# Counting edges on TensorE: addresses in bytes, block numbers loaded between the products of h, and key one-hots laid out number by number

## The chip, the cores and the metric

The kernel runs on one core of one Trainium2 chip. The metric is the time of one execution on the device in microseconds. Engines are named as the profile names them: PE is TensorE (PEld its weight loads), DVE is VectorE, ACT is ScalarE, POOL is GpSimd, SP is SyncE, and a q behind a name (PEldq, POOLq) means its sequencer.

## What is computed

Four layers of a graph network on 1024 tokens of width 512, with 16384 edges whose destinations come sorted. Only the first layer is touched. Its part of the reference:

```python
h = x @ W + b
adj = jnp.zeros((N, N)).at[row, col].set(1.0)
adj = adj.at[col, row].set(1.0) + jnp.eye(N)
adj = adj / jnp.maximum(adj.sum(axis=1, keepdims=True), 1.0)
out = diffusion_weights[0] * h
cur = h
for i in range(3):
    cur = adj @ cur
    out = out + diffusion_weights[i + 1] * cur
return relu(out)
```

A routed layer of 64 experts, a mean over neighbours (which uses the edge counts again) and a routed layer of 8 experts follow.

## The kernel before

The whole program is written out engine by engine, with semaphores by hand, so the order on each engine is the order of the code.

**Start.** SP loads x, the edge pairs and W, then issues the zero stores into slot_in, slot_out, sorted_in and sorted_out (their semaphore is zeroed). DVE normalises x, PE transposes it, ACT evacuates. Edges are sorted by destination, so a chunk of 128 edges falls into one block of 16 destinations, but for a few. DVE and PE count "violations" of what the scheme assumes. POOL loads that number (L456), branches on it (L457), in the bad case sorts all edges anew, and then in either case raises edges_final (L527). DVE waits for edges_final (L808) before its second edges_to_float and the small operations behind it; with them PE makes the columns of edges (L1223 to L1226: transposes and small products, raising cols_done), and DVE copies them out (L826 to L830). The last copy is words: 32 integers, each the block numbers of four chunks, 6 bits each (words_ready, L831).

**h.** PE computes h in eight products (tiles) of four matmuls of 128x512 (L1217) into four banks; the edge columns stand behind product 0. DVE evacuates each tile (L855). A tile from the fifth on waits for the evacuation four before it.

**Counting (L1233 to L1271).** Destinations form 64 blocks of 16, sources two halves of four numbers by 128. For each half h, PSUM as a whole (8 banks) is 64 slots of 64 columns: block b, and in it a column for each pair of destination in the block and source number in the half. Each chunk of 128 edges is one matmul: stationary the one-hot of the source within 128 (oh_lo, 128x128), moving the one-hot of the key (oh_key, 128x64), added into the slot of the chunk's block. heads(h) does the same for the first edges of each block that stand in another block's chunk: 64 matmuls in fixed slots, which also open the banks. chunks has 128 matmuls, in four batches of 32. Its slot comes from a register: block_numbers loads 16 words with one TENSOR_LOAD (L1248) ahead of batches 0 and 2 of each half, and each chunk works out its block from its word (L1241). As built, that is one register instruction ("FUSED_REGOPS" in the trace) of four operations for the numbers 0 and 3 of a word (modulo or divide, times 64, times 4, plus the base), of five (divide and modulo) for 1 and 2.

**One-hots.** DVE makes them with one TENSOR_TENSOR is_equal each of iota (fp16) against an edge's value (fp32, repeated along the inner run, L838): heads_lo twice, heads_key(0), then lo and key batches in turn; key batches are 32x64 numbers. They stand between the evacuations of h.

**Around.** Before heads(0), PE waits for banks_free, which DVE raises behind evacuation 7 of h. At the end of a half (m_done) ACT evacuates the even banks and DVE the odd ones (evac_back); each then raises banks_free once. Half 1 follows, then transposes of the counts (L1281), the sums and signs on DVE and ACT, and three steps of products S x cur on PE (L1303). DVE evacuates a step's eight tiles with three operations each (L921 to L923), after a wait for zeroed (L915), and PE starts step 1 when all eight are done.

Of the kernel before, what the change touches and what calls it, by code (L numbers as in the profile page):

```python
# [5 lines left out]
ALU = mybir.AluOpType  # L6
# [5 lines left out]
I32 = mybir.dt.int32  # L12
U32 = mybir.dt.uint32
X = mybir.AxisListType.X

P = 128
# [6 lines left out]
NB = 64  # L23
BN = N // NB
HS = NT // 2
KB = BN * HS
BATCH = 32
NBATCH = EC // BATCH
PACK = 4
# [24 lines left out]
def build(nc, x, pairs, w0, b0, dw, rwT, rbias, sgT, suT, sdT, we0, wc, wn, b1, gwT, we1, sw1T, sw2T, out):  # L54
# [7 lines left out]
    with ExitStack() as ctx:  # L62
# [3 lines left out]
        def sem(name):  # L66
            return ctx.enter_context(nc.semaphore(name))
# [74 lines left out]
        key_words = (ring_words[:, 2048:6144], xnT_words)  # L142
        oh_key = [w.bitcast(BF16).rearrange("p (c n) -> p c n", c=EC) for w in key_words]
        hd_lo = heads_mem[:, 0:4096].bitcast(BF16).rearrange("p (b n) -> p b n", b=NB)
        hd_key = [heads_mem[:, 4096 + 2048 * h:6144 + 2048 * h].bitcast(BF16).rearrange("p (b n) -> p b n", b=NB) for h in range(2)]
        backT = [back0[:], cur1_lo[:].rearrange("p i d -> p (i d)").rearrange("p (b n) -> p b n", b=HS)]
# [3 lines left out]
        blk = zone[:, 16768:16896]  # L150
        edge_f = zone[:, 16896:17280].rearrange("p (t c) -> p t c", t=3)
        hi_f = zone[:, 17280:17408]
# [5 lines left out]
        on_chunk = zone[:, 18144:18208]  # L158
        edge_x = zone[:, 18208:18400].rearrange("p (t b) -> p t b", t=3)
        small = zone[:, 18400:18408]  # L160
# [64 lines left out]
        oh_ready = sem("oh_ready")  # L225
        banks_free = sem("banks_free")
        m_done, m_evac_a, m_evac_v = sem("m_done"), sem("m_evac_a"), sem("m_evac_v")
# [196 lines left out]
        def _(pool):  # L424
            steps = [0]

            def link(ins):

                steps[0] += 1
                ins.then_inc(pool_step, 1)  # L430
                pool.wait_ge(pool_step, steps[0])
# [24 lines left out]
            bad = pool.value_load(viol[0:1, 0:1], min_val=0, max_val=NE)  # L456
            with pool.If(bad > 0):  # L457
                gs = [0]
# [67 lines left out]
                sort_by(P)  # L526
            pool.sem_inc(edges_final, 1)  # L527

# [70 lines left out]
        def _(sc):  # L599
# [20 lines left out]

            def evac_back(h):
                sc.wait_ge(m_done, h + 1)
                for b in range(0, NT, 2):
                    copy(backT[h][:, :, b * P:(b + 1) * P], ps[:, b, :].rearrange("p (n s) -> p s n", s=HS)).then_inc(m_evac_a, 1)
                sc.wait_ge(m_evac_a, (h + 1) * NT // 2)
                sc.sem_inc(banks_free, 1)
# [5 lines left out]
            evac_back(1)  # L632

# [111 lines left out]
        def _(ve):  # L745
# [79 lines left out]
            ve.wait_ge(cols_done, 1)  # L825
            v.tensor_copy(edge_f, ps[:, 5, 0:3 * P].rearrange("p (t c) -> p t c", t=3))  # L826
            v.tensor_copy(edge_x[:, 0, :], ps[:, 6, 0:NB])
            for h in range(2):
                v.scalar_tensor_tensor(edge_x[:, 1 + h, :], iota[:, 0:NB], -float(KB), ps[:, 6, (1 + h) * NB:(2 + h) * NB], ALU.mult, ALU.add)
            link(v.tensor_copy(words[:], ps[0:1, 6, 3 * NB:3 * NB + EC // PACK]))  # L830
# [10 lines left out]
            def heads_lo(lo, hi):  # L841
                onehots(hd_lo[:, lo:hi, :], edge_x[:, 0, lo:hi], 0)

            def heads_key(h):
                onehots(hd_key[h][:, 1:NB, :], edge_x[:, 1 + h, 1:NB], h * HS)

            def chunks_lo(j):
                onehots(oh_lo[:, j * BATCH:(j + 1) * BATCH, :], edge_f[:, 0, j * BATCH:(j + 1) * BATCH], 0)

            def chunks_key(h, j):  # L850
                onehots(oh_key[h][:, j * BATCH:(j + 1) * BATCH, :], edge_f[:, 1 + h, j * BATCH:(j + 1) * BATCH], h * HS)

# [3 lines left out]

            def evac_back(h):
                ve.wait_ge(m_done, h + 1)
                for b in range(1, NT, 2):
                    v.tensor_copy(backT[h][:, :, b * P:(b + 1) * P], ps[:, b, :].rearrange("p (n s) -> p s n", s=HS)).then_inc(m_evac_v, 1)  # L860
                ve.wait_ge(m_evac_v, (h + 1) * NT // 2)
                ve.sem_inc(banks_free, 1)

# [13 lines left out]
            evacuate_h(7)  # L877
            ve.wait_ge(h_evac, NT)
            ve.sem_inc(banks_free, 1)
# [6 lines left out]
            evac_back(0)  # L886
# [3 lines left out]
            evac_back(1)  # L890

# [295 lines left out]
        def _(pe):  # L1187
# [20 lines left out]
            for i in range(NT):  # L1208
                transpose_rows(0, i)
            pe.wait_ge(ld_w0, 16)  # L1210
# [17 lines left out]
            slots = ps[:].rearrange("p b n -> p (b n)").rearrange("p (b n) -> p b n", n=KB)  # L1228

            def outer(o, lo, key, first):  # L1230
                return t_.matmul(o, lo, key, start=first, stop=False, skip_group_check=True)  # L1231

            def heads(h):  # L1233

                outer(slots[:, 0, :], zerob, iota[:, 0:KB], True)
                for b in range(1, NB):
                    outer(slots[:, b, :], hd_lo[:, b, :], hd_key[h][:, b, :], b % (NB // NT) == 0)

            def chunks(h, j, loaded):
# [5 lines left out]
            def block_numbers(j):  # L1245

                n = 2 * BATCH // PACK
                _, loaded = nc.values_load_multi_w_load_instructions(  # L1248
                    words[0:1, j // 2 * n:(j // 2 + 1) * n], engines=[mybir.EngineType.PE], min_val=0, max_val=NB ** PACK - 1,
                    skip_runtime_bounds_check_because="four block numbers of 6 bits, each a shifted destination under 1024")  # L1250
                return loaded

            pe.wait_ge(words_ready, 1)
            pe.wait_ge(banks_free, 1)
            pe.wait_ge(oh_ready, 3)
            heads(0)
            for j in range(NBATCH):
                pe.wait_ge(oh_ready, 3 + 2 * (j + 1))
                if j % 2 == 0:
                    loaded = block_numbers(j)  # L1260
                last = chunks(0, j, loaded)
            last.then_inc(m_done, 1)
            pe.wait_ge(banks_free, 3)
            pe.wait_ge(oh_ready, 4 + 2 * NBATCH)
            heads(1)
            for j in range(NBATCH):
                pe.wait_ge(oh_ready, 4 + 2 * NBATCH + j + 1)
                if j % 2 == 0:
                    loaded = block_numbers(j)
                last = chunks(1, j, loaded)  # L1270
            last.then_inc(m_done, 1)  # L1271

            pe.wait_ge(m_evac_a, NT)
            pe.wait_ge(m_evac_v, NT)
            for a in range(NT):
# [325 lines left out]
```

## Time and profile before

| | |
|---|---|
| runs | 1050.84 us median of 3 (1048.99 to 1058.47) |
| profiled execution | 1053.11 us, its span 1051.5 us |
| PE busy | 908.5 us, 86% of the span |
| DVE busy | 408.5 us, 39% |
| ACT, POOL busy | 141.4 us (13%), 206.9 us (20%) |
| mean granted TensorE clock | 0.922 of full speed |
| PE L1231 in the chain that ended last | 4% of the span |

The span runs from the first to the last instruction; the profiled execution's own time is 1.6 us more. "issue" is time in which an engine waited for nothing that the profile shows; the sequencer's own records tell what it did there. A granted clock of 1.00 is 2.4 GHz, of 0.50 is 1.2 GHz.

### The profile page before, as it was taken

To read this page: it belongs to the slowest core of one execution; us is meant where nothing else is said; L and a number is where in the kernel's file an instruction comes from. 1 tells how busy PE (TensorE), PEld (TensorE's weight loads), DVE (VectorE), ACT (ScalarE), POOL (GpSimd) and SP (SyncE) were. 2 spreads that over 40 slices of the span, in tenths; PEclk is the share of its full clock that TensorE was granted. 3 is DMA by queue.
4 is the path that set the end of the run, shared out by engine and by line. 5 is a ranking of instruction groups with operands and counts; after the bars stand their busy time and mean duration, and the time that the engine had idled before them with its cause. 6 is when DMAs were issued, how large, how long until landed. Compare 5 with 4: busy or idle time off the path is not lost.

```text
span 1051.5 us, 15720 instructions
## 1 busy us (share of the span) xinstructions
PE 908.5 (86%) x4785; PEld 611.8 (58%) x4786; DVE 408.5 (39%) x739; ACT 141.4 (13%) x289; POOL 206.9 (20%) x272
## 2 busy tenths in 40 slices
PE   4967779999899897999999899899837889999991
PEld 2434377877444464776766675667523338747870
DVE  5996075466851221212122212121216875332112
ACT  2102050002100011111111111111111111111110
POOL 1000000000376011111112112111237850020003
PEclk9965559999999899999999999999987999899996
DMA  9999950023344268987789979997946530067965
GB/s 323 395 386 387 384 195 22 1 80 132 118 189 169 66 237 312 373 313 272 245 290 355 389 273 325 347 388 260 345 151 177 163 101 1 1 235 268 365 232 180
DMA packets 74322, 248.21 MB, mean 236 GB/s; under 512 B 13071, under 2 KB 13711, under 8 KB 64416
## 3 DMA queue, kind: packets, MB, share of 16 engines
q1 hardware_dynamic: 53584, 200.08, 52.3%
q0 software_dynamic: 18816, 44.05, 12.5%
q10 hardware_dynamic: 1872, 3.41, 0.8%
q8 instruction: 32, 0.52, 0.2%
q14 instruction: 18, 0.15, 0.0%
HBM read 164.94 MB, written 83.36 MB: 236 GB/s over the span
## 4 chain that ended last, share of the span: by engine, by line
PE 72%; DVE 11%; DMA 8%; issue 6%; POOL 1%; ACT 1%; POOLq 0%; SPq 0%; ACTq 0%; DVEq 0%
PE ps L1191 60%; PE ps L1231 4%; PE ps L1374 4%; DMA ring<-in_we 2%; DMA zone<-sorted_in 2%; DVE xres L1106 2%; DVE zone L838 2%; PE ps L1376 1%; PE ps L1281 1%; DVE heads_mem L838 1%; DMA zone<-slot_out,gki 1%; PE ps L1202 1%; DMA zone<-in_we 1%; DVE ring L838 1%; DMA xres<-in_x 1%
## 5 line engine op out<-in xcount | busy, mean ns | idle before, releaser
L1191 PE MATMUL ps<-zone 128*128 128x128 f32 (+4 forms) x1198 | 218.7, 368 | 29.8 <-DVE zone L800 14.8
L1191 PEld LDWEIGHTS ps<-zone 128*128 128x128 f32 (+1 forms) x1198 | 146.2, 176 | 87.3 <-issue 74.0
L542 POOL DMA_DIRECT2D slot_out<-xnT x128 | 73.7, 576 | 365.1 <-ACT xnT L601 358.4
L1191 PE MATMUL ps<-ring,zone 128*64 128x256 f32 (+1 forms) x568 | 104.5, 432 | 8.2 <-issue 7.2
L1033 DVE TENSOR_TENSOR zone<-zone,ps 128x256 f32<-128x256 f32 (+1 forms) x49 | 23.0, 470 | 223.0 <-ACT zone L669 223.0
L1191 PE MATMUL ps<-zone,ring 128*128 128x128 f32 (+1 forms) x704 | 100.5, 303 | 3.8 <-DMA ring<-in_we 2.9
L535 POOL DMA_INDIRECT slot_in<-xn,dki x48 | 47.3, 985 | 283.9 <-issue 283.9
L1191 PEld LDWEIGHTS ps<-zone,ring 128*128 128x128 f32 x704 | 97.3, 197 | 7.6 <-issue 7.3
L1022 DVE COPY zone<-ps 128x512 f32<-128x512 f32 (+1 forms) x77 | 58.0, 753 | 86.3 <-PE ps L1374 45.0
L1191 PE MATMUL ps<-cur_hi,S 128*128 128x512 f32 x192 | 77.6, 404 | 9.9 <-issue 5.3
L601 ACT ACTIVATE xnT<-ps 128x512 f32<-128x512 f32 (+1 forms) x109 | 59.2, 543 | 179.2 <-PE ps L1191 119.5
L1191 PE MATMUL ps<-cur_lo,S 128*128 128x512 f32 x192 | 76.6, 399 | 0.0
L1191 PEld LDWEIGHTS ps<-ring,zone 128*64 128x64 f32 (+1 forms) x568 | 47.6, 149 | 47.2 <-issue 34.8
L1191 PE MATMUL ps<-xnT,zone 128*128 128x512 f32 x160 | 72.0, 608 | 0.0
L1191 PE MATMUL ps<-zone,xnT 128*128 128x512 f32 x128 | 61.5, 637 | 5.5 <-ACT xnT L601 5.5
L1374 PE MATMUL ps<-ident,zone 128*128 128x128 f32 (+1 forms) x308 | 56.8, 278 | 10.4 <-issue 4.0
L1374 PEld LDWEIGHTS ps<-ident,zone 128*128 128x128 f32 (+1 forms) x308 | 33.3, 141 | 43.8 <-issue 37.0
L578 POOL DMA_INDIRECT zone<-slot_out,gki x48 | 54.0, 1126 | 18.2 <-issue 9.9
L669 ACT ACTIVATE zone<-ps 128x256 f32<-128x256 f32 (+1 forms) x49 | 20.7, 423 | 248.7 <-PE ps L1191 248.7
L1191 PEld LDWEIGHTS ps<-xnT,zone 128*128 128x128 f32 x160 | 30.8, 195 | 36.7 <-issue 36.5
L1106 DVE SCALAR_TENSOR_TENSOR xres<-zone,gk,xres 128x512 f32<-128x512 f32 x48 | 39.2, 816 | 23.8 <-DMA zone<-slot_out,gki 20.7
L1191 PEld LDWEIGHTS ps<-cur_hi,S 128*128 128x128 f32 x192 | 37.2, 194 | 18.7 <-issue 5.5
(229 smaller groups left out, 892.7 us busy)
## 6 DMA issues: line engine op xcount, KB each, us to landing
ring<-in_we SPq DMA_DIRECT2D x39, 1536.0 KB, 8.7
zone<-in_we SPq DMA_DIRECT2D x32, 1536.0 KB, 8.9
slot_in<-zone SPq DMA_DIRECT2D x1, 24576.0 KB, 68.7
slot_out<-zone SPq DMA_DIRECT2D x1, 16384.0 KB, 110.8
zone<-slot_in SPq DMA_DIRECT2D x36, 256.0 KB, 7.5
spare<-in_we SPq DMA_DIRECT2D x6, 1536.0 KB, 8.0
slot_out<-xnT POOLq DMA_DIRECT2D x54, 128.0 KB, 6.4
zone<-slot_in SPq DMA_DIRECT2D x46, 128.0 KB, 7.4
```

The source lines that it names most:

```text
L535: pool.indirect_dma_start(slot_in, bass.IndirectOffsetOnAxis(dki[:, k, i:i + 1], 0), xn[:, i, :], None, bounds_check=SLOTS - 1, oob_is_err ...
L542: pool.dma_start(rows_, src).then_inc(o_stored[u], 16)
L578: pool.indirect_dma_start(gathered(j), None, slot_out, bass.IndirectOffsetOnAxis(gki[:, k, i:i + 1], 0), bounds_check=SLOTS - 1, oob_is_er ...
L601: return nc.scalar.activation(o, i, ACT.Copy)
L669: nc.scalar.activation(sil[:, u, :].rearrange("p (f n) -> p f n", f=KF)[:, :, 0:n], ps[:, 2 * u, 0:KF * CAP].rearrange("p (f n) -> p f n", ...
L838: v.tensor_tensor(o, iota[:, first_value:first_value + width].unsqueeze(1).broadcast_to([P, n, width]), values.unsqueeze(2).broadcast_to([ ...
L1022: v.tensor_copy(xT[:, u, :].rearrange("p (b k n) -> p b k n", b=2, k=2)[:, :, :, 0:n], ps[:, 4:6, 0:2 * CAP].rearrange("p b (k n) -> p b k ...
L1033: v.tensor_tensor(act[:, u, :, 0:n], sil[:, u, :].rearrange("p (f n) -> p f n", f=KF)[:, :, 0:n], ps[:, 2 * u + 1, 0:KF * CAP].rearrange(" ...
L1106: v.scalar_tensor_tensor(xres[:, i, :], gathered(j), gk[:, k, i:i + 1], xres[:, i, :], ALU.mult, ALU.add).then_inc(gat_used, 1)
L1191: return t_.matmul(o, l, r, start=start, stop=stop)
L1231: return t_.matmul(o, lo, key, start=first, stop=False, skip_group_check=True)
L1374: last = t_.transpose(ps[:, 4 + k // 2, o:o + first], xg[u][0:first, k * P:(k + 1) * P], ident[0:first, 0:first])
```

## The change

Five things are changed, all in the edge counting.

1. POOL's branch is turned round: without violations it raises edges_final at once, and the sort stands in the else part.
2. The words are loaded in four loads of 8, behind products 1 to 4 of h, into 32 registers that both halves use. Half 0 then works out addresses as before; half 1 uses other formulas, and reuses the address registers of number 1 of the first 16 words.
3. The slot's offset is taken in bytes (256 a block), one multiplication less. In half 1 the numbers 0 and 3 are masked with an AND. As built that AND is an instruction of its own ahead of the fused one.
4. Key one-hots are laid out as (batch, number, chunk), in fp16 values against a table steps16 (made by POOL), chunk innermost. A chunk's moving operand then takes every 32nd number. heads_key becomes two batches of 32 blocks.
5. banks_free is gone: heads(0) waits for h_evac itself, heads(1) for the evacuations; ACT evacuates banks 0 to 4 of half 0 and DVE banks 5 to 7, and key batch (1, 0) stands ahead of DVE's part.

```diff
+            pool.iota(steps16, pattern=[[1, KB + HS], [0, BATCH]], base=0, channel_multiplier=0, allow_small_or_imprecise_dtypes=True)
...
-            with pool.If(bad > 0):
+            with pool.If(bad < 1):
+                pool.sem_inc(edges_final, 1)
+            with pool.Else():
...
-            pool.sem_inc(edges_final, 1)
+                pool.sem_inc(edges_final, 1)
...
+            def keys(o, values, h):
+
+                v.tensor_tensor(o, values.unsqueeze(1).broadcast_to([P, KB, BATCH]), steps16[:, h * HS:h * HS + KB, :], ALU.is_equal).then_inc(oh_ready, 1)
...
             def heads_key(h):
-                onehots(hd_key[h][:, 1:NB, :], edge_x[:, 1 + h, 1:NB], h * HS)
+                for j in range(NB // BATCH):
+                    keys(hd_key[h][:, j], head_key[:, h, j * BATCH:(j + 1) * BATCH], h)
...
             heads_key(1)
-            for j in range(NBATCH):
+            chunks_key(1, 0)
+            evac_back(0, range(AB, NT))
+            for j in range(1, NBATCH):
                 chunks_key(1, j)
-            evac_back(0)
...
+                if 1 <= i <= LOADS:
+
+                    if i == 1:
+                        pe.wait_ge(words_ready, 1)
+                    loaded += block_numbers(i - 1)
...
+            def block_of(c, h):
+
+                word, i = loaded[c // PACK], c % PACK
+                if h == 0 or (i == 1 and c < PACK * KEPT):
+                    return (word // NB ** i) % NB
+                if i in (0, PACK - 1):
+                    return (word & (NB - 1) * NB ** i) // NB ** i
+                return (word % NB ** (i + 1)) // NB ** i
+
+            def chunks(h, j):
                 for c in range(j * BATCH, (j + 1) * BATCH):
-                    block_ = (loaded[c % (2 * BATCH) // PACK] // NB ** (c % PACK)) % NB
-                    last = outer(slots[:, bass.ds(block_, 1), :].rearrange("p o n -> p (o n)"), oh_lo[:, c, :], oh_key[h][:, c, :], False)
+                    slot = slot_bytes[:, bass.ds(block_of(c, h) * (4 * KB), 4 * KB)].bitcast(F32)
+                    last = outer(slot, oh_lo[:, c, :], oh_key[h][:, c // BATCH, :, c % BATCH], False)
```

How the instructions stand. On PE, from product 1 of h (ps<-ring,xnT, four matmuls each) to the first chunk; before:

```order
L1191 MATMUL ps<-ring,xnT 128x512 [waits tr_evac]
L1191 MATMUL ps<-ring,xnT 128x512 x3
L1191 MATMUL ps<-ring,xnT 128x512 [waits tr_evac]
L1191 MATMUL ps<-ring,xnT 128x512 x3
...
L1231 MATMUL ps<-iota,zone 128x64 [waits oh_ready,banks_free,words_ready]
L1231 MATMUL ps<-heads_mem 128x64 x63
L1248 TENSOR_LOAD words [waits oh_ready]
L1231 ISA
L1231 MATMUL ps<-ring,zone 128x64
```

The same place with the change:

```order
L1201 MATMUL ps<-ring,xnT 128x512 [waits tr_evac]
L1201 MATMUL ps<-ring,xnT 128x512 x3
L1226 TENSOR_LOAD words [waits words_ready]
L1201 MATMUL ps<-ring,xnT 128x512 [waits tr_evac]
L1201 MATMUL ps<-ring,xnT 128x512 x3
L1226 TENSOR_LOAD words
...
L1259 MATMUL ps<-iota,zone 128x64 [waits oh_ready,h_evac]
L1259 MATMUL ps<-heads_mem 128x64 x63
L1259 ISA [waits oh_ready]
L1259 MATMUL ps<-ring,zone 128x64
```

The load left the place between the heads (ps<-heads_mem) and the chunks, and the loads stand between products. ISA is the fused register instruction.

On PE at the start of half 1 with the change; before, each matmul of a chunk had one ISA ahead of it, as above:

```order
L1259 MATMUL ps<-heads_mem 128x64 x63
L1259 REGISTER_ALU [waits oh_ready]
L1259 ISA
L1259 MATMUL ps<-xnT,zone 128x64 x2
L1259 ISA
L1259 MATMUL ps<-xnT,zone 128x64
L1259 REGISTER_ALU
L1259 ISA
L1259 MATMUL ps<-xnT,zone 128x64
```

These are the chunks 0 to 3: number 0 has an AND ahead of its fused instruction, number 1 (the second matmul of x2) has none at all, number 3 has an AND again.

On POOL, behind the load of the count; before:

```order
L456 TENSOR_LOAD viol [waits viol_ready]
L456 ISA x2
L457 COMPARE_AND_BRANCH
L473 CAST zone<-pair_i 128x128
L476 TENSOR_SCALAR zone<-zone 128x128 [waits g_step]
```

With the change:

```order
L462 TENSOR_LOAD viol [waits viol_ready]
L462 ISA x2
L463 COMPARE_AND_BRANCH
L463 UNCONDITIONAL_BRANCH
L481 CAST zone<-pair_i 128x128
```

The sort (from the CAST on) followed the branch, and edges_final came behind it; now the raising of edges_final (not shown in such rows) stands between the two branches.

## Rows read from the trace of the kernel before

**Rows 1.** The page: span and instructions, and the chain that ended last by engine.

```profile
span 1051.5 us, 15720 instructions
PE 72%; DVE 11%; DMA 8%; issue 6%; POOL 1%; ACT 1%; POOLq 0%; SPq 0%; ACTq 0%; DVEq 0%
```

**Rows 2.** Chain of waits, 14 to 60 us: start us, us, what.

```profile
18.32 5.72 issue
```

**Rows 3.** Timeline of PE, 0 to 120 us: start, us, instruction, [idle before <-releaser].

```profile
22.21 3.60 PE L1191 MATMUL ps<-ring,xnT 128*128 128x512 f32 x8
27.47 0.55 PE L1223 MATMUL ps<-ident,zone 128*128 128x128 f32 x3 [1.66 <-DVE zone L823]
28.71 24.30 PE L1191 MATMUL ps<-ring,xnT 128*128 128x512 f32 x56
54.58 0.19 PE L1231 MATMUL ps<-iota,zone 128*128 128x64 f16 x1 [1.57 <-issue]
59.92 13.04 PE L1231 MATMUL ps<-ring,zone 128*128 128x64 bf16 x64 [3.31 <-issue]
115.53 13.05 PE L1231 MATMUL ps<-xnT,zone 128*128 128x64 bf16 x64 [3.86 <-issue]
```

**Rows 4.** Timeline of DVE, 24 to 55 us.

```profile
24.17 0.29 DVE L783 CAST zone<-pair_i 128x256 f32<-128x256 int32 x1 [5.52 <-POOLq L527]
29.68 0.17 DVE L830 CAST words<-ps 1x32 int32<-1x32 f32 x1
53.14 1.28 DVE L855 TENSOR_TENSOR xn<-ps,b0b 128x512 f32<-128x512 f32 x2
```

**Rows 5.** PE's sequencer, by line: ns min/median/max, first and last start us.

```profile
L1248 PEldq TENSOR_LOAD <-words x4: 3667/3760/3862, 55.9 to 111.5; - x4
L1255 PEldq EVENT_SEMAPHORE  x1: 8865/8865/8865, 45.7 to 45.7; - x1
L1231 PEldq FUSED_REGOPS  x1: 137/137/137, 60.7 to 60.7; - x1
L1231 PEldq FUSED_REGOPS  x1: 94/94/94, 61.1 to 61.1; - x1
L257 PEldq TENSOR_LOAD <-size_words x16: 302/313/880, 353.2 to 750.2; - x16
L1367 PEldq FUSED_REGOPS  x14: 47/48/52, 389.7 to 727.3; - x14
L1367 PEldq ALU_OP  x14: 36/36/36, 400.9 to 740.5; - x14
L290 PEldq COMPARE_BRANCH  x246: 67/204/3379, 354.0 to 771.7; - x123
```

**Rows 6.** Groups of DVE by form, 0 to 135 us: busy us, mean ns.

```profile
L838 DVE TENSOR_TENSOR zone<-iota,zone 128x4096 bf16<-128x4096 f16 x4 | 17.7, 4418 | 0.1
L838 DVE TENSOR_TENSOR ring<-iota,zone 128x2048 bf16<-128x2048 f16 x4 | 9.1, 2282 | 0.0
L783 DVE CAST zone<-pair_i 128x256 f32<-128x256 int32 x2 | 0.6, 290 | 5.5 <-POOLq L527 5.5
L786 DVE CAST zone<-zone 128x128 f32<-128x128 int32 x2 | 0.5, 227 | 0.1
```

**Rows 7.** Windows of PE: stretch, its us, PE busy (x), PEclk, DMA share, GB/s.

```profile
54.50:56.70 2.20, 2.03 (x64) 1.00 1.03 387
92.30:95.95 3.65, 3.55 (x64) 0.53 1.03 384
135.00:139.20 4.20, 4.20 (x22) 0.50 0.73 278
139.20:145.00 5.80, 5.80 (x28) 0.50 0.00 0
```

**Rows 8.** Timeline at the end of half 0.

```profile
89.75 2.07 ACT L601 ACTIVATE back<-ps 128x512 fp32r<-128x512 f32 x4 [34.66 <-PE ps L1231]
```

**Rows 9.** Timeline of DVE in step 0, its eighth evacuation.

```profile
181.36 0.75 DVE L921 TENSOR_SCALAR cur_hi<-ps,rsum 128x512 fp32r<-128x512 f32 x1 [1.43 <-PE ps L1191]
```

More of the change, by code:

```diff
@@ L27 @@
 BATCH = 32
+AB = 5
+KEPT = 16
 NBATCH = EC // BATCH
@@ L619, in _, with evac_back @@
                 copy(cur0_hi[:, i, :], xn[:, i, :]).then_inc(h_hi, 1)
-            def evac_back(h):
+            def evac_back(h, banks):
                 sc.wait_ge(m_done, h + 1)
-                for b in range(0, NT, 2):
+                for b in banks:
                     copy(backT[h][:, :, b * P:(b + 1) * P], ps[:, b, :].rearrange("p (n s) -> p s n", s=HS)).then_inc(m_evac_a, 1)
-                sc.wait_ge(m_evac_a, (h + 1) * NT // 2)
-                sc.sem_inc(banks_free, 1)
-            evac_back(0)
+            evac_back(0, range(AB))
             for i in range(NT):
@@ L631, in _ @@
                 nc.scalar.activation(xn[:, i, :], xn[:, i, :], ACT.Copy, scale=dwb[:, 0:1]).then_inc(h_term, 1)
-            evac_back(1)
+            evac_back(1, range(0, NT, 2))
             def copy_counts(a):
@@ L825, in _ @@
             ve.wait_ge(cols_done, 1)
[L826 to L827 removed]
+            v.tensor_copy(edge_lo, ps[:, 5, 0:P])
+            v.tensor_copy(edge_key, ps[:, 5, P:3 * P].rearrange("p (t c) -> p t c", t=2))
+            v.tensor_copy(head_lo, ps[:, 6, 0:NB])
             for h in range(2):
[L829 removed]
+                v.scalar_tensor_tensor(head_key[:, h, :], iota[:, 0:NB], -float(KB), ps[:, 6, (1 + h) * NB:(2 + h) * NB], ALU.mult, ALU.add)
             link(v.tensor_copy(words[:], ps[0:1, 6, 3 * NB:3 * NB + EC // PACK]))
@@ L855, in evacuate_h, with evac_back @@
                 v.tensor_tensor(xn[:, i, :], ps[:, H_BANKS[i % 4], :], b0b[:], ALU.add).then_inc(h_evac, 1)
-            def evac_back(h):
+            def evac_back(h, banks):
                 ve.wait_ge(m_done, h + 1)
-                for b in range(1, NT, 2):
+                for b in banks:
                     v.tensor_copy(backT[h][:, :, b * P:(b + 1) * P], ps[:, b, :].rearrange("p (n s) -> p s n", s=HS)).then_inc(m_evac_v, 1)
-                ve.wait_ge(m_evac_v, (h + 1) * NT // 2)
-                ve.sem_inc(banks_free, 1)
             heads_lo(1, NB // 2)
@@ L889, in _ @@
                 v.tensor_tensor(cur0_lo[:, i, :], xn[:, i, :], cur0_hi[:, i, :].bitcast(F32), ALU.subtract).then_inc(h_lo, 1)
-            evac_back(1)
+            evac_back(1, range(1, NT, 2))
             def counts_and_sum(a):
@@ L1209, in _, with block_numbers @@
                 transpose_rows(0, i)
+            LOADS = 4
+            loaded = []
+            def block_numbers(part):
+                n = EC // PACK // LOADS
+                _, values = nc.values_load_multi_w_load_instructions(
+                    words[0:1, part * n:(part + 1) * n], engines=[mybir.EngineType.PE], min_val=0, max_val=NB ** PACK - 1,
+                    skip_runtime_bounds_check_because="four block numbers of 6 bits, each a shifted destination under 1024")
+                return values
             pe.wait_ge(ld_w0, 16)
@@ L1240, in chunks @@
+            def chunks(h, j):
                 for c in range(j * BATCH, (j + 1) * BATCH):
-                    block_ = (loaded[c % (2 * BATCH) // PACK] // NB ** (c % PACK)) % NB
-                    last = outer(slots[:, bass.ds(block_, 1), :].rearrange("p o n -> p (o n)"), oh_lo[:, c, :], oh_key[h][:, c, :], False)
-                return last
[L1245 to L1251, printed above, removed]
@@ L1253, in _ @@
-            pe.wait_ge(words_ready, 1)
-            pe.wait_ge(banks_free, 1)
-            pe.wait_ge(oh_ready, 3)
+                    slot = slot_bytes[:, bass.ds(block_of(c, h) * (4 * KB), 4 * KB)].bitcast(F32)
+                    last = outer(slot, oh_lo[:, c, :], oh_key[h][:, c // BATCH, :, c % BATCH], False)
+                return last
+            pe.wait_ge(h_evac, NT)
+            pe.wait_ge(oh_ready, 4)
             heads(0)
             for j in range(NBATCH):
[L1258 to L1261, printed above, removed]
+                pe.wait_ge(oh_ready, 4 + 2 * (j + 1))
+                last = chunks(0, j)
@@ L1262, in _ @@
             last.then_inc(m_done, 1)
-            pe.wait_ge(banks_free, 3)
-            pe.wait_ge(oh_ready, 4 + 2 * NBATCH)
+            pe.wait_ge(oh_ready, 6 + 2 * NBATCH)
+            pe.wait_ge(m_evac_a, AB)
+            pe.wait_ge(m_evac_v, NT - AB)
             heads(1)
             for j in range(NBATCH):
[L1267 to L1270, printed above, removed]
+                pe.wait_ge(oh_ready, 6 + 2 * NBATCH + j + 1)
+                last = chunks(1, j)
```

31 lines of the change are left out of this document (16 added, 15 removed).

## Prediction, before the changed kernel was timed

> **What bounds the kernel now.** I read the page first: TensorE (PE) carries most of the chain that ended last [rows 1], so a change pays where it shortens PE's own sequence or what PE waits for. The edge counting lies between about 24 and 131 us of the span. There I took the timelines of PE and DVE, then the sequencer's own records, since its stalls appear elsewhere only as "issue".
>
> What the reader is to see, in order of time. (a) POOL tests the count of violations with a branch that ends at 18.32, and nothing follows for 5.72 us [rows 2]; only then does DVE start its second edges_to_float at 24.17, after 5.52 us of idling that POOL's L527 ends [rows 4]. PE has finished product 0 of h (22.21 + 3.60 = 25.81) and stands 1.66 us before the transposes of the edge columns at 27.47 [rows 3]. (b) The products then run in a row from 28.71 to 53.01; heads(0) starts at 54.58, after the last two evacuations, 53.14 + 1.28 = 54.42 [rows 3, 4]. (c) In each half of the counting PE issues 64 head products and 128 chunks. The chunks come in four groups of 64, the first taking 13.04 us and the last 13.05, so 204 ns a chunk, and before these two PE stands 3.31 and 3.86 us [rows 3]. Its sequencer is then in TENSOR_LOAD: four of them, 3667 to 3862 ns, median 3760 [rows 5]. Chunks are bound by the sequencer too: of 204 ns the register instruction alone is 94 to 137 [rows 5], whereas bare head products follow each other at 3.55/64 = 55 ns even close to the 1.2 GHz level [rows 7] (granted clock 0.53). So the four loads and the 256 register instructions are on the path, and DVE's one-hots are not, so long as they keep ahead.
>
> **The change, part by part.**
>
> *POOL's branch.* Now the case without violations comes first, and the semaphore stands right behind the branch. DVE is free from 18.65 (24.17 − 5.52) and restarts there; its chain to the transposes took 27.47 − 24.17 = 3.3, ending near 22.0, before product 0 ends. Now PE sets the time: the transposes start near 25.65 and product 1 follows after 28.71 − 27.47 = 1.24, at 26.9. All products move by **−1.8 us**. That is less than DVE's 5.5, because product 0 is next late. The new POOL iota stands ahead of const_ready, in POOL's first ten microseconds, while POOL's branch at 18.3 waits for PE's sum: nothing.
>
> *Last evacuation.* Products end at 51.2. DVE, with shorter key one-hots (below), already waits for product 7, and heads(0) starts one evacuation later, 51.2 + 0.68 + two semaphore steps of 0.05 = 52.0. The gap of 1.57 [rows 3] shrinks to 0.8: **−0.75**.
>
> *Word loads.* The four loads of 16 words leave the chunks: 4 × 3.76 = 15.05, and a sequencer step of about 0.05 behind each, together **−15.25**. Four loads of 8 words go between products 1 and 5. One word costs little (313 ns, median) and 16 cost 3760, so 8 cost 313 + 7 × 230 = 1.9 us, by interpolation. Do they hide? The sequencer runs far ahead: it stood at the wait behind all products at 45.7 and waited 8.87 there, 7 us before PE was done with them [rows 5], and a product lasts 24.30/7 = 3.47. The one tight place is the first load: the words are ready about 1.45 after product 1 starts (before: 29.68 + 0.17 and a step, 29.9, against 28.71, [rows 3, 4], plus one more copy of 0.25), so it ends 3.4 after it, as the product ends. I charge **+0.1**; later loads have a product each. If 8 words cost what 16 do, it would be +1.8 and three times about +0.9, +4.4 in all: the upper bound.
>
> *Addresses, half 0.* One of two multiplications goes from each of 128 chunks. Multiply and add together are 48 ns; divide, multiply, multiply, add are 94, and with a modulo 137 [rows 5]. So a modulo or divide is about 40, and the second multiply 94 − 48 − 40 = 6 to 7: 128 × 7 ns = **−0.9** (bounds 0 and 128 × 40 ns = 5.1).
>
> *Addresses, half 1.* Numbers 0 and 3 of each word now use an AND that stands as an instruction of its own: the nearest row, ALU_OP, is 36 ns, plus a step to the next one of about 55: between the load's end (55.9 + 3.76) and the first chunk at 59.92 [rows 3, 5] lie one register instruction of about 0.1 and two steps, for which 0.11 to 0.16 is left. Number 0: 91 + 48 against 94 (four operations before, as number 3), +45. Number 3: 91 + 87 against 94, +84. Times 32 each: +4.1. Sixteen kept addresses need no register instruction: 137 ns and part of a step, about 150 × 16 = −2.4. The other 48 lose the multiply, −0.3. Together **+1.4** (bounds −2 if the AND hides in the queue, +3).
>
> *One-hots of the keys.* 2048 numbers took 2282 ns, one per clock of DVE [rows 6]. A CAST of 256 numbers takes 290 against 227 for 128: half a nanosecond each, so DVE can do two per clock. A TENSOR_TENSOR doing so is not in this trace. Bounds are 2.28 and 1.2 us. I take 1.2, since in all three operands the inner run is now contiguous two-byte numbers. By that DVE, done with evacuation 7 at 51.9, ends batches 1, 2 and 3 of half 0 at 57.6, 63.2 and 68.8 (4.42 + 1.2 each). PE's sequencer reached the first load at 55.9 [rows 5], 1.3 after heads(0) began; now it reaches chunk 0 at 53.3 and, at 197 ns a chunk, batches 1 to 3 at 59.6, 65.9 and 72.2: covered. With 2.28 they end at 60.5, 67.2 and 73.9, and PE comes 1.85 later: still covered. The price of the slow case is only heads(0) starting after evacuation 7 at 53.85 instead of 52.0, **+1.85**.
>
> *Banks between the halves.* ACT takes five of eight banks, 5 × 2.07/4 = 2.6 from the end of a half; before, PE's next products came 2.6 after 89.75, at 92.35 (window from 92.3) [rows 7, 8]: nothing. The other three key batches of half 1 end 1.9 + 3.6 us after half 0; PE needs the first of them 2.6 + 2.5 + 6 us after it.
>
> *Strided moving operand.* A column of a one-hot now lies 64 bytes from the next. No row here has such a product. Chunks have room: 55 ns of PE work in 195 of sequencer. Head products have none: below, nothing; above, heads(0) at the pace of the cold heads(1), 55 for 32 ns [rows 7], +1.5. I take nothing, as nearer to the contiguous rows. Against it speaks the Trainium skill ("Advanced Engine Details and Errata", SBUF Cachelines): full speed wants at least two accesses to each 16-byte line, and this stride gives one. By that rule at half pace the sum would be 1.5 us worse; no row of before shows it.
>
> *Behind the counting.* Transposes and sums (DVE) and the S stage shift as a block. Next late would be DVE's wait for the zero stores: DMA is busy to 139.2 [rows 7], and DVE's first evacuation of step 0 cannot start before that. The eighth of step 0, for which step 1 waits, starts at 181.36 and would now at 164.1; three operations of 0.75 an evacuation [rows 9] let all eight end by 139.2 + 8 × 2.3 = 157.6 if they started then: nothing, with some 8 us in hand. Without that cover each us of delay would be a us.
>
> **Sum.** −1.8 − 0.75 − 15.25 + 0.1 − 0.9 + 1.4 = −17.2. Against the profiled run: span 1051.5 to 1034.3, its own time 1053.1 to 1035.9. The median of the runs shown is 2.3 lower, 1050.84, and gives 1033.6; I say **1034**.
>
> **Rivals.** *(1) Loads not hidden.* For: the tight first load and the unknown price of 8 words. Against: the 7 us lead of the sequencer. +4.4: 1038. Chance 0.1. *(2) Strided reads are really slow, the side of slower.* The place is the 126 head products, then all 256 chunks. With s ns per product the heads cost 126 s − 5.5 us (now 2.0 and 3.5), and beyond 195 ns each chunk pays too. The gain of 17.2 is gone at s = 180; at four cold cycles a column (213 ns) it is +21.3 and 256 × 18 ns = +4.6: 1060. At 107 ns it is +8: 1042. For: nothing in the trace; against: the room of 140 ns per chunk. Chances 0.04 for the first, 0.05 for about 1042. *(3) The POOL branch gains nothing*, its semaphore late all the same: +1.8, 1036. Chance 0.06. *(4) Code that lies elsewhere.* Of 246 branches of the expert loop on PE (L290, median 204 ns) the longest took 3379 [rows 5]; with more instructions ahead of the loop such a one may come or go, 3.2 us each. This widens the range and changes no sign.
>
> **Chances and range.** Forecast within 1028 and 1038: 0.75. A measurement of this kernel can tell about 1%, 10.5 us, from no change; faster by more means under 1040.3. Faster 0.88, same 0.08, slower 0.04. Range 1028 to 1041: below with the multiply's bound or a spared branch; above with the loads' or the one-hots' bound and one slow branch more.
>
> **What would show it.** DVE's second edges_to_float near 18.7; product 1 of h near 26.9, heads(0) near 52.0; TENSOR_LOADs of about 1.9 us between products, none among chunks; key one-hots of 1.2 us; groups of 64 chunks in 12.6 us in half 0, in half 1 12.5 (with kept addresses) and 14.9; the last chunk of each half near 78.6 and 111.4. Wrong would be: PE idle between products 1 and 4, head products above 32 and 55 ns, chunk groups waiting for DVE, or step 0's last evacuation late.

## The result and the profile after

The changed kernel took 1037.55 us, the median of four executions (1034.14 to 1039.99), beside 1052.3 for the kernel before (1048.99 to 1058.47): ratio 0.985, 95% interval 0.982 to 0.988. A second set of six executions gave 1039.51 and 0.985 again (0.982 to 0.988). So it is faster by some 14 to 15 us, where 17 were forecast. The profiled execution is the fastest of its four, 1034.14 us with a span of 1032.5. Single executions of one kernel differ by 5 us and more here; the two profiles of the changed kernel part mostly in the last 150 us of the span. For the counting I therefore read a steadier mark: the start of the first product with S, 150.48 before.

PE's timeline with the change, 14 to 50, 50 to 119 and at 137 us (start us, us, instruction, [idle before <-releaser]):

```profile
26.42 23.95 PE L1201 MATMUL ps<-ring,xnT 128*128 128x512 f32 x55
...
51.58 0.20 PE L1259 MATMUL ps<-iota,zone 128*128 128x64 f16 x1 [0.79 <-DVE xn L867]
51.62 7.11 PE L1259 MATMUL ps<-heads_mem 128*128 128x64 bf16 x63
58.55 23.04 PE L1259 MATMUL ps<-ring,zone 128*128 128x64 bf16 x128
84.28 0.21 PE L1259 MATMUL ps<-iota,zone 128*128 128x64 f16 x1 [2.69 <-ACT back L609]
84.31 7.11 PE L1259 MATMUL ps<-heads_mem 128*128 128x64 bf16 x63
91.25 23.96 PE L1259 MATMUL ps<-xnT,zone 128*128 128x64 bf16 x128
...
137.12 0.76 PE L1201 MATMUL ps<-cur_hi,S 128*128 128x512 f32 x1 [5.36 <-issue]
```

These lines answer to [rows 3]. The 3.31 and 3.86 us of "issue" within the counting are gone. Heads(0) starts at 51.58 instead of 54.58, the gap ahead of it is 0.79. Longer than before are the heads: 7.11 us in either half, for 2.03 and 3.55 before [rows 7]. Chunks follow at 23.04/128 = 180 and 23.96/128 = 187 ns on average instead of 204. The first product with S starts at 137.12, so 13.36 us are won up to there.

POOL's sequencer, PE's sequencer and DVE, by line (ns min/median/max, first and last start us):

```profile
L463 POOLq COMPARE_BRANCH  x2: 38/39/40, 18.4 to 18.6; - x2
...
L1226 PEldq TENSOR_LOAD <-words x4: 1985/2006/2175, 27.7 to 34.2; - x4
...
L1259 PEldq FUSED_REGOPS  x240: 47/88/138, 56.6 to 114.8; - x120
L1259 PEldq ALU_OP  x64: 32/32/42, 89.3 to 114.7; - x64
...
L853 DVE TENSOR_TENSOR ring<-zone x4: 1211/1219/1220, 46.7 to 66.7; 128x2048 bf16<-128x2048 f16 x4
```

The branch no longer holds anybody for 5.7 us [rows 2]. The loads end before the products do, and PE's row of products 1 to 7 (26.42, above) has no idle time in it. 2048 key numbers take 1.22 us, where they took 2.28 [rows 6].

The granted clock beside it, windows of PE (stretch, its us, then busy us (x) of PE, PEld, DVE, ACT and POOL, PEclk, DMA share, GB/s):

```profile
54.00:56.00 2.00, 2.00 (x20) 2.00 (x19) 2.00 (x2) 0.00 (x0) 0.00 (x0) 1.00 1.03 390
84.40:91.20 6.80, 6.80 (x64) 6.80 (x63) 6.76 (x11) 3.52 (x6) 0.00 (x0) 0.50 1.04 391
```

A head product takes 110 ns at 2.4 GHz (first window) and at 1.2 GHz (second): 7.11/64 both times. So it isn't TensorE's clock that sets this pace. The Trainium skill ("Advanced Engine Details and Errata", SBUF Cachelines) asks for two hits on a 16-byte line for full pace, and says that another line on each access costs; by that rule these products are slow, and the trace agrees, but with 110 for 32 ns the price is well over the half pace that I had put beside it.

### The profile page after: what moved, and what is told of

Read it like the earlier page. It is cut to its first block, busy times and chain, and to the rows that moved or that the text cites. A ratio compares the mean times of both kernels' runs of the same rounds, so it can differ in the third digit from the quotient of the medians.

```text
span 1032.5 us, 15769 instructions
## 1 busy us (share of the span) xinstructions
PE 909.3 (88%) x4785; PEld 616.7 (60%) x4786; DVE 395.5 (38%) x741; ACT 141.8 (14%) x290; POOL 208.8 (20%) x273
## 4 chain that ended last, share of the span: by engine, by line
PE 78%; DMA 8%; DVE 7%; issue 4%; ACT 1%; POOL 1%; POOLq 0%; ACTq 0%; SPq 0%; DVEq 0%
PE ps L1201 64%; PE ps L1259 6%; PE ps L1399 4%; DMA zone<-in_we 3%; DVE xres L1116 2%; PE ps L1401 1%; PE ps L1306 1%; PE ps L1212 1%; DMA ring<-in_we 1%; DMA zone<-slot_out,gki 1%; DMA zone<-sorted_in 1%; DMA xres<-in_x 1%; DVE stats L778 1%; DMA zone<-sorted_out,d1i 1%; ACT xnT L609 1%
## 5 line engine op out<-in xcount | busy, mean ns | idle before, releaser
L1116 DVE SCALAR_TENSOR_TENSOR xres<-zone,gk,xres 128x512 f32<-128x512 f32 x48 | 39.2, 817 | 23.4 <-DMA zone<-slot_out,gki 20.4
```

The source lines that it names most:

```text
L1116: v.scalar_tensor_tensor(xres[:, i, :], gathered(j), gk[:, k, i:i + 1], xres[:, i, :], ALU.mult, ALU.add).then_inc(gat_used, 1)
```

## The experiments

Two theories after the result. A: what is missing of the gain went into the head products, since their moving operand steps by 64 bytes. B: they are slow for another reason, or the register instructions (the AND above all) ate it. "S at" is the start of the first product with S in the profiled execution.

| kernel | S at, us | median us | ratio to before, 95% |
|---|---|---|---|
| before | 150.48 | 1050.6 to 1055.1 (by group of runs) | |
| changed | 137.12 | 1037.55 | 0.985 (0.982 to 0.988) |
| changed, again | 137.44 | 1039.51 | 0.985 (0.982 to 0.988) |
| head keys in rows | 130.79 | 1031.77 | 0.979 (0.975 to 0.982) |
| all keys in rows | 131.92 | 1032.41 | 0.979 (0.975 to 0.982) |
| no AND | 132.30 | 1033.88 | 0.980 (0.976 to 0.983) |
| head keys in rows, no AND | 126.90 | 1032.17 | 0.978 (0.975 to 0.981) |
| four steps in heads(0) | 135.93 | 1040.17 (two) | 0.986 (0.981 to 0.991) |
| branch only, on the kernel before | 149.71 | 1051.10 | 0.998 (0.995 to 1.000) |
| loads back | 152.92 | 1055.61 | 1.002 (0.999 to 1.004) |
| pairs, no AND | 126.18 | 1028.75 | 0.979 (0.976 to 0.983) |
| old slots in half 0 | 141.03 | 1035.70 (one) | |
| none kept | 140.92 | 1039.68 (one) | |

### Head keys in rows

```diff
-                    keys(hd_key[h][:, j], head_key[:, h, j * BATCH:(j + 1) * BATCH], h)
+                    onehots(hd_key[h][:, j * BATCH:(j + 1) * BATCH, :], head_key[:, h, j * BATCH:(j + 1) * BATCH], h * HS)
...
-                    outer(slots[:, b, :], hd_lo[:, b, :], hd_key[h][:, b // BATCH, :, b % BATCH], b % (NB // NT) == 0)
+                    outer(slots[:, b, :], hd_lo[:, b, :], hd_key[h][:, b, :], b % (NB // NT) == 0)
```

> The changed kernel with one thing undone: the one-hots of the head keys lie again as (block, number), so the moving operand of a head product takes neighbouring numbers; the chunks keep the new layout. Theory A (reading every 32nd number holds TensorE to 110 ns a head product): head products follow at 32 ns in half 0 and at 55 ns in half 1, so heads take 2.0 and 3.5 us instead of 7.1 twice. The sequencer then has no lead any more, in which some 25 chunks of each half followed at 110 ns, so less than 5.1 + 3.6 comes back: chunk addresses begin 1.3 us after the heads, at 52.9, half 0 ends near 77.7 (81.6 in the changed kernel), half 1 near 107.5 (115.2), the first product with S starts near 129.4 (137.1). Time about 1030. Theory B (the head products are slow for another reason, for instance their place behind the products of h): 110 ns stays, and the time stays at 1037. DVE's head one-hots, now with the inner run repeating one number: 1.2 us each if fp16 is what makes them fast, 1.15 becoming 2.3 if the contiguous inner run is; it changes nothing on the path.

The timeline of PE:

```profile
51.40 0.20 PE L1259 MATMUL ps<-iota,zone 128*128 128x64 f16 x1 [0.78 <-DVE xn L867]
51.44 2.00 PE L1259 MATMUL ps<-heads_mem 128*128 128x64 bf16 x63
53.27 24.55 PE L1259 MATMUL ps<-ring,zone 128*128 128x64 bf16 x128
80.52 0.21 PE L1259 MATMUL ps<-iota,zone 128*128 128x64 f16 x1 [2.69 <-ACT back L609]
80.55 3.27 PE L1259 MATMUL ps<-heads_mem 128*128 128x64 bf16 x63
83.65 25.23 PE L1259 MATMUL ps<-xnT,zone 128*128 128x64 bf16 x128
```

Theory A holds: the same products at the same place take 2.0 and 3.3 us. The heads are 5.1 + 3.8 = 8.9 us shorter, but the mark moves only 6.33 (7.7 expected). The chunks tell why: they now take 24.55 and 25.23 us, for 23.04 and 23.96 behind slow heads. There the first 23 chunks of half 0 follow each other at 110 ns, the pace of a strided product, since their addresses were ready. PE's sequencer runs ahead of PE, but only by a part of the heads. The first register instruction stands at 56.6 in the changed kernel, when PE is at product (56.6 − 51.6)/0.11 = 45 of 64, and at 52.8 here, (52.8 − 51.4)/0.030 = 46: a lead of 18 or 19 products (some 38 instructions with their weight loads), at either pace. So slow heads delay the addresses by 45 of their 64 products: 45 × (110 − 29) ns = 3.6 us in half 0, and half 0 indeed lasts 77.8 − 51.4 = 26.4 instead of 81.6 − 51.6 = 30.0. In half 1 it is 45 × (110 − 51) = 2.7; measured 31.1 instead of 33.6. The other 19 products were covered.

### All keys in rows

The edit is the same for chunks_key and the chunks' moving operand.

> The changed kernel with all key one-hots back in the layout (chunk, number), values still fp16. Theory A: what the new layout bought was only DVE time. If a batch of keys takes 2.28 us again, DVE ends batches 1 to 3 of half 0 at 58.1, 64.7 and 71.4, and TensorE's sequencer asks for them at 59.1, 65.3 and 71.5: just covered, so the same as the run with only the head keys undone, 1030, within 1 us. Theory B (DVE becomes the bound of half 0 without the new layout, which would be the reason for it): waits for DVE between the batches of half 0, half 0 ends 2 us or more later, 1032 to 1034.

Its timeline of DVE:

```profile
49.18 2.28 DVE L845 TENSOR_TENSOR ring<-iota,zone 128x2048 bf16<-128x2048 f16 x1
51.38 1.28 DVE L867 TENSOR_TENSOR xn<-ps,b0b 128x512 f32<-128x512 f32 x2
```

fp16 values alone make DVE no faster (2.28 us again). A second reading: batch (0, 0), 1.07 longer, now pushes the last evacuation, and heads(0) starts at 52.72 instead of 51.40. The gap ahead of it is 1.67 us for 0.78, so 0.9 of this is DVE's; the other 0.4 is a later product 1 in this execution (26.75 for 26.31). The prediction had named this price of slow one-hots (up to 1.85); the expectation left it out. From there to the last chunk it is 79.0 − 52.7 = 26.3, as with only the head keys in rows: no batch of half 0 waits for DVE, and chunks at 191 ns don't feel the step. So the new layout is worth 0.9 us on this path and costs 6.3: theory A, but for that 0.9.

### No AND

```diff
-                if i in (0, PACK - 1):
-                    return (word & (NB - 1) * NB ** i) // NB ** i
+                if i == 0:
+                    return (word + NB) % NB
+                if i == PACK - 1:
+                    return (word * 2) // (2 * NB ** i)
```

> The changed kernel with other formulas for the numbers 0 and 3 in half 1: (word + 64) mod 64, and word x 2 divided by 2 x 64^3. They need no AND of their own, and the compiler does not take them for those of half 0. Theory A (the AND and the step behind it are on the path of the sequencer): the distance from a chunk's register instruction to the next falls from 218 to about 174 ns at number 0 and from 250 to 174 at number 3, 32 x 0.12 = 3.8 us less in half 1, a little of it covered by the slow heads: 3.5 us less, 1034. Theory B (it hides in the queue ahead of TensorE): no change.

The timeline of PE in half 1:

```profile
84.23 7.11 PE L1259 MATMUL ps<-heads_mem 128*128 128x64 bf16 x63
91.17 19.24 PE L1259 MATMUL ps<-xnT,zone 128*128 128x64 bf16 x128
```

The chunks of half 1 take 19.24 instead of 23.96: 4.7 us, more than the 3.8 of the estimate. In the last 64 chunks the median distance from the chunk ahead to number 0 falls from 223 to 170 ns and to number 3 from 254 to 166, 141 in all; × 32 = 4.5. The ANDs are on the path. The first 66 chunks of this half follow at 110 ns: with addresses this cheap behind slow heads, chunks too run at the pace of their strided reads. In the changed kernel 28 did.

### Both

> Head keys in rows again and no AND in half 1, both. If both theories A hold and add: 7.7 + 3.8 = 11.5 us less than the changed kernel, 1026, the first product with S near 125.6. If the slow heads covered the ANDs, less than the sum of the two; if each is theory B, 1037.

S at 126.90, 10.2 less than in the changed kernel, though heads(0) started 0.65 later in this execution; with that it is 10.9, nearly the sum 6.3 + 4.8 = 11.1. The two add. Against the kernel before, the mark moved by 23.6 us and the median by 23.0 (1055.14 to 1032.17): they agree. It is the single edits whose medians moved more than their marks, 23.4 for 19.7 with the head keys in rows and 21.3 for 18.2 without the ANDs, so the medians alone don't show that the two add. The intervals are 3.6 us to either side; what gave those 3 us later on stays open.

### Four steps in heads(0)

```diff
+            def heads_steps(g, G):
+                o = hd_key[0].rearrange("p j n c -> p (j n c)")[:, g * 16 * KB:(g + 1) * 16 * KB].rearrange("p (j n c) -> p j n c", n=KB, c=G)
...
+                    for g, G in enumerate(RUNS):
+                        heads_steps(g, G)
```

RUNS is (2, 4, 8, 16).

> The changed kernel, with the head keys of half 0 in four groups of 16 blocks whose one-hots interleave 2, 4, 8 and 16 blocks (32 in the changed kernel, 1 in the one before): a head product's moving operand then steps by 4, 8, 16 and 32 bytes. Theory A (a read pays for each 16-byte line it enters, and with two or more numbers out of a line nothing is seen; the rule of the Trainium skill, Advanced Engine Details and Errata, SBUF Cachelines): 32 ns a product for the first two groups, 110 for the last two. Theory B (any step costs, whatever its size): 110 ns in all four. Theory C (the cost grows with the step): four rising values up to 110. By theory A heads(0) takes 16 x (0.032 x 2 + 0.110 x 2) = 4.5 us instead of 7.1. On DVE the same groups tell how long the contiguous inner run must be: 1024 numbers took about 0.6 us with a run of 32; as many with runs of 2 to 16 take 0.6 each, or up to 1.1.

Windows of PE alone, cut where the groups of 16 products lie (counts include those still running when a stretch begins):

```profile
52.35:52.80 0.45, 0.45 (x15) 1.00 0.99 373
52.83:53.73 0.90, 0.90 (x22) 1.00 1.01 378
53.73:55.58 1.85, 1.85 (x20) 1.00 1.04 391
55.58:57.50 1.92, 1.92 (x19) 0.60 1.05 391
```

From start to start the products follow at 30 ns (step 4 bytes), 60 (8 bytes), 116 (16 bytes) and 118 (32 bytes). None of the three theories as written. The cost doubles from 4 to 8 and from 8 to 16 bytes and then stays, as if each 16-byte line of a partition cost about 1.8 ns: 64 columns are 32 lines at 8 bytes (60/32 = 1.9) and 64 from 16 bytes on (116/64 = 1.8). At 4 bytes they are 16 lines (30/16 = 1.9), but contiguous columns, 8 lines, take 29 as well, so there another limit may set the pace. That lines are the cause is argued from these steps, and it leaves open why 64 bytes take 110 and 16 bytes 116. The granted clock was 1.00 in the first three stretches and 0.60 in the last. The Trainium skill's rule (SBUF Cachelines, above) would have the 8-byte step, with two numbers to a line, at full pace; here it costs twice as much, and the measurement decides. At 2.4 GHz four numbers of a line are enough, and two are not.

On DVE the four groups of 1024 numbers took 1025, 678, 677 and 677 ns, in their order: a run of four numbers is enough for its fast pace, a run of two is not.

### Branch only, on the kernel before

```diff
-            with pool.If(bad > 0):
+            with pool.If(bad < 1):
+                pool.sem_inc(edges_final, 1)
+            with pool.Else():
...
-            pool.sem_inc(edges_final, 1)
+                pool.sem_inc(edges_final, 1)
```

> The kernel before with POOL's branch alone turned round. Theory A: DVE restarts at 18.7 instead of 24.2, product 1 of h starts 2.3 us earlier (26.4, as in the changed kernel), and everything behind it moves along: the first product with S at 148.2 instead of 150.5, the time 2 us less. Theory B (the 2.3 us came from the other edits around the edge columns): product 1 stays near 28.7, no change.

The timeline of PE, from product 0 of h:

```profile
22.53 3.60 PE L1193 MATMUL ps<-ring,xnT 128*128 128x512 f32 x8
25.96 0.49 PE L1225 MATMUL ps<-ident,zone 128*128 128x128 f32 x3
...
27.15 24.30 PE L1193 MATMUL ps<-ring,xnT 128*128 128x512 f32 x56
```

Theory A in kind: product 1 starts at 27.15 for 28.71, 1.56 less, and PE has no gap any more. Product 0 started 0.32 later here than before, 0.42 earlier in the changed kernel (21.79), which is the difference to 2.3. At the mark 0.77 is left, for 2.3 expected: besides the later product 0, the four gaps ahead of the chunks sum to 14.3 us for 13.8 and the chunks to 52.2 for 52.0. The ratio, 0.998 (0.995 to 1.000), fits anything from 0 to 5 us and so proves nothing of 1 or 2.

### Loads back

> The changed kernel with its words loaded where the kernel before loads them, 16 at a time ahead of batches 0 and 2 of each half; both halves use the formulas of half 0, and no address is kept. Theory A (the sequencer sets the pace of the counting, so a load there is paid in full, even behind slow heads): 4 x 3.8 = 15.2 us more for the loads, 16 x 0.19 = 3.1 more for the kept addresses, 4.7 less for the ANDs that are gone: +13.6, the first product with S at 150.7, the time about 1051. Theory B (the loads lie beside the slow heads and were hidden in part): the first load of each half costs only what it outlasts the heads, 1.9 us, together 3.8 less than A, +9.8.

The loads stand again inside chunks(h, j), as in the kernel before; the formulas of half 1 are those of half 0, so the ANDs are gone, and no address is kept.

The loads in the sequencer's records, then the timeline of PE in half 0:

```profile
L1226 PEldq TENSOR_LOAD <-words x4: 3922/3948/4072, 57.3 to 114.4; - x4
```

```profile
52.30 7.11 PE L1256 MATMUL ps<-heads_mem 128*128 128x64 bf16 x63
61.60 12.40 PE L1256 MATMUL ps<-ring,zone 128*128 128x64 bf16 x64 [2.18 <-issue]
77.92 12.48 PE L1256 MATMUL ps<-ring,zone 128*128 128x64 bf16 x64 [3.92 <-issue]
```

S at 152.92, 15.5 to 15.8 more than the changed kernel: theory A (13.6), and more. Of the 1.9 to 2.2 beyond 13.6, 0.8 are the loads themselves, 3.95 instead of 3.76 us each; 0.4 to 0.8 is a later product 0; 0.4 is the order of modulo and divide in half 1 (207 for 199 ns from chunk to chunk, 48 times). The gap behind the heads is only 2.18 us, so a load looks half hidden. It is not: the load starts 5.0 us after the heads instead of 1.3 [rows 3, 5], since slow heads held the sequencer. The visible gap shrinks by what the heads grew. This edit gives all of the change back. It also takes away the ANDs (4.7 us less) and the kept addresses (3.2 more), which nearly cancel, so moving the loads is the gain.

### Pairs, no AND

```diff
+STEP = 2
...
+                g = BATCH // STEP
+                v.tensor_tensor(o, values.rearrange("p (j c) -> p j c", c=STEP).unsqueeze(2).broadcast_to([P, g, KB, STEP]),
+                                steps16[:, h * HS:h * HS + KB, 0:STEP].unsqueeze(1).broadcast_to([P, g, KB, STEP]), ALU.is_equal).then_inc(oh_ready, 1)
```

> The changed kernel with all key one-hots interleaved by 2 (a moving operand steps by 4 bytes) instead of 32, and without the ANDs of half 1. From the steps measured in the run with four steps (30 ns a product at 4 bytes, and DVE as fast as with a run of 32) both engines should be fast: heads 2.0 and 3.3 to 3.5 us, 2048 key numbers in 1.2 to 1.3 us, head keys 2.3 to 2.7 in all. The first product with S at 126.5 (126.9 with heads in rows and no AND, 137.1 in the changed kernel), the time about 1029, 10 less than the changed kernel and 24 less than the kernel before. Rival: DVE needs longer for 16 pairs of 64 than for one run of 32, above 2 us for 2048 numbers; then the end of half 0 waits for it, and 1031 or more.

The timeline of PE, then DVE's batches of keys by line:

```profile
51.58 2.05 PE L1262 MATMUL ps<-heads_mem 128*128 128x64 bf16 x63
53.47 24.47 PE L1262 MATMUL ps<-ring,zone 128*128 128x64 bf16 x128
80.63 0.21 PE L1262 MATMUL ps<-iota,zone 128*128 128x64 f16 x1 [2.69 <-ACT back L610]
80.66 3.27 PE L1262 MATMUL ps<-heads_mem 128*128 128x64 bf16 x63
83.77 20.51 PE L1262 MATMUL ps<-xnT,zone 128*128 128x64 bf16 x128
```

```profile
L855 DVE TENSOR_TENSOR ring<-zone x4: 1876/1878/1907, 48.0 to 68.0; 128x2048 bf16<-128x2048 f16 x4
```

S at 126.18, median 1028.75 beside 1050.63 for the kernel before in the same group of runs: 22 us less, where the changed kernel had 14 to 15 less. It is level with the head keys in rows and no AND (ratio 0.979 for 0.978): the mark is 0.7 earlier, as heads(0) is (51.54 for 52.23). Half 1 lasts 23.6 us in both, from its heads to its last chunk, though the chunks of the other kernel still step by 64 bytes: behind fast heads their slow reads cost nothing in sum. DVE's part of the expectation was wrong: 1.88 us, not 1.2, which the run with four steps had already shown (1025 ns for 1024 numbers), had I read it by group and not as a sum. PE never waits for it, so it costs nothing here.

### The prices of single address terms

The first of the two takes the slot of half 0 from slots, in columns, again; the second sets KEPT to 0.

> The changed kernel with the old slot offset (times 64, times 4) in half 0: one multiplication more in 128 register instructions of half 0, and the kept addresses of half 1 are gone with it, since half 1 no longer shares them. Predicted price of the multiplication was 7 ns; the records of the two kernels suggest 9 to 10: number 0's instruction 97 instead of 88 ns, the groups of half 0 longer by 0.6 us each. If a multiplication hides in the queue, half 0 is as long as before.

> The changed kernel with no address kept from half 0: number 1 of all words is worked out in half 1. From the distances in the changed kernel's records (15 ns behind a kept one, 199 behind one worked out) 16 x 0.18 = 2.9 us more in half 1, the first product with S at 140.0; by my prediction's price, 150 ns each, 2.4 us more. If the slow heads cover it, less than 1.

The chunks of half 0 with the old slots:

```profile
59.23 24.20 PE L1259 MATMUL ps<-ring,zone 128*128 128x64 bf16 x128
```

Those of half 1 with none kept:

```profile
91.84 27.18 PE L1259 MATMUL ps<-xnT,zone 128*128 128x64 bf16 x128
```

The multiplication costs (24.20 − 23.04)/128 = 9 ns a chunk; the median distances say the same, 175 for 166 ns at number 0 and 216 for 207 at number 2. The kept addresses save 27.18 − 23.96 = 3.2 us, 200 ns each: behind a kept number the sequencer issues at once. The old slots' half 1, without kept addresses too, took 26.04, not 27.18. There the block numbers of number 1 were kept: its register instruction takes 43 ns in the first 64 chunks, and the chunk follows after 121 ns instead of 202. 16 × 0.08 = 1.3 us, about the difference of 1.1.

## Why the prediction came out as it did

Measured against each step, in the order of the prediction.

- **POOL's branch.** DVE restarted at 18.69 (18.65 to 18.7 forecast), product 1 at 26.42 (26.9). Right; the 0.4 to 0.5 beyond it is an earlier product 0, not the branch.
- **Last evacuation.** Gap 0.79 (0.8), heads(0) at 51.58 (52.0). Right.
- **Word loads.** 2.0 us each (1.9), PE without a gap. Right, and the run with the loads back shows that this is the gain.
- **Strided moving operand.** This is the step that failed: "I take nothing, as nearer to the contiguous rows". A product takes 110 ns. My rival 2 had the pace (107 ns) and gave 8 us; it costs 6.3 at the mark, because 19 of 64 products lie beside the sequencer's work, which the rival's 126 s left out. The "room of 140 ns per chunk" that I set against it was true of most chunks and said nothing of heads. Half 0 shows it clean: 26.6 us forecast from the first head to the last chunk, 26.4 measured with the head keys in rows, 30.0 with the change.
- **Addresses, half 0.** A multiplication is 9 ns, not 7: 1.2 us instead of 0.9. The 94 ns that I took [rows 5] was that of a first word; of the 128 register instructions of half 0, 59 took 96 or 97, and with the change 59 took 87 or 88.
- **Addresses, half 1.** Forecast +4.1 for the ANDs, −2.4 for the kept addresses and −0.3 for the other 48. The ANDs were right: in the last 64 chunks number 0 follows after 223 ns for 175 before and number 3 after 254 for 174, × 32 = 4.1. (The 4.7 of the run without ANDs is against formulas that have one multiplication less.) An AND stands 93 ns ahead of the instruction behind it, 91 forecast. Kept addresses save 3.2, and 3.5 against the kernel before; the other 48 follow 17 ns sooner (number 2: 199 for 216), 0.8 us. In sum about −0.2 for +1.4: two terms were sized too small. Half 1, from the end of half 0 to its own, came out at 33.6 for 32.8: its slow heads cost 2.5, and 1.7 came back, 1.6 of it here.
- **DVE.** 1.22 us for 2048 numbers, and never in the way: right. Step 0's eighth evacuation started at 168.55 (181.36 before, 164.1 forecast) and waited only for PE: right in kind, later by what the sum missed.
- **Code that lies elsewhere.** Below. No net effect that I could see.

Sum at the mark: forecast −17.2, measured −13.4; 6.3 lost to the step, 2.5 better than forecast elsewhere (0.45 of it before heads(0)). The medians say −14 to −15. The forecast of 1034 was 3.5 low, inside the range and on the right side; the mechanism that I had left out of it at a chance of 0.05 was there. That the time still fell within 1028 to 1038 is in part luck: terms sized too small elsewhere gave 2.5 us back.

Why did the span of the profiled execution fall by 19 us and not 13.4? The shift between the two profiles is 12.4 us at 897 of the changed kernel's span and 19.0 at its end. In the second profile of the changed kernel it is 10.3 at the end. So this part belongs to the executions.

**Slow branches.** PE's L290, with the change L295 (ns min/median/max); the changed kernel, the same in its second profile, and the kernel with the branch only:

```profile
L295 PEldq COMPARE_BRANCH  x246: 67/204/446, 341.2 to 759.9; - x123
```

```profile
L295 PEldq COMPARE_BRANCH  x246: 67/204/806, 343.3 to 762.1; - x123
```

```profile
L290 PEldq COMPARE_BRANCH  x246: 68/204/2926, 353.9 to 771.7; - x123
```

The branches of over 2.6 us are absent twice in the changed kernel. The kernel before and the one with the branch only have theirs at the same three places (near 403 and 410 us, and near 755 at another line, L303). The other traces say the same: all six kernels without the ANDs have two of 2.6 to 3.6 us in the first loop of experts, all seven profiles with the ANDs have none above 1.2. So they belong to the build; what in its code brings them stays open. The two are worth 3.6 us where they stand (the shift grows from 12.4 to 16.0 between 392 and 418 us of before), but 23 us further on it is 13.5 again and at 511 us 12.1: what follows waits for something else. My ± 3.2 for each was too much.

## What to carry to other kernels

Before you lay an operand out for one engine, price how every other engine reads it, product by product; a product that has slack (the chunks) says nothing of a bare one beside it (the heads). Where a sequencer sets the pace, count instructions until its work begins, not the length of PE's row: a slow stretch on PE is paid up to the lead that the queue allows, here 19 products. And a load or a wait in such a stream is worth its full length even where PE's gap shows only half of it.

## What the runs showed of the hardware

- A moving operand of 64 two-byte columns, from start to start: 30 ns at a 4-byte step, 60 at 8, 116 at 16 (granted clock 1.00), 118 at 32 (0.60), 110 at 64 bytes at both clock levels; contiguous 29 at 2.4 GHz and 53 at 1.2.
- PE's sequencer got 16 to 19 products (with their weight loads) ahead of PE and no further, at 29, 53, 110 and 118 ns a product.
- An is_equal over two-byte numbers on DVE takes 0.6 to 0.7 ns a number with inner runs of 4 or more in all operands, 0.9 to 1.0 with runs of 2, 1.1 where one operand repeats a number along the run.
- A TENSOR_LOAD of PE: 2.0 us for 8 words, 3.76 and 3.95 (medians of two kernels) for 16.
- An AND that stands alone holds the sequencer for 93 ns, though its record has 32; against a formula without it, it cost 53 ns a chunk at number 0 and 88 at number 3.
